# Attention weights of seven of ten source tiles: ScalarE prepares the bent row, VectorE multiplies it by the counts

## The diff under test

`RAISED = 7`: for source tiles 0 to 6 ScalarE computes max(fall / s_tall - 1, 0) (Relu with a column as scale and a bias of -1) and writes it into `hn`, whose normalised inputs have been read by then; VectorE adds 1 and multiplies by the counts in a single instruction over 128x896. For these tiles s_tall holds the inverse, and s_gain takes it up: exp(s_up / SLOPE) in place of exp(s_up). Tiles 7 to 9 stay as before, as three instructions of 128x128.

```diff
--- before.py
+++ after.py
@@ -43,6 +43,7 @@
 HOTS_BEFORE = (0, *accumulate(TILES))
 AHEAD = 63
 CELL_SETS = 4
+RAISED = 7
 LANES_MADE = (2, 3, 4, 4, 5, 5, 5, 6, 6, 6, 7, 7, 7, 7, 8, 8, 8, 8, 8, 8)
 OPENING = 14
 SLOW = 5
@@ -211,12 +212,14 @@
         s_peak = sb("s_peak", [P, 1], F32)
         s_back = sb("s_back", [P, 1], F32)
         s_tall = sb("s_tall", [P, NT], F32)
+        below_one = sb("below_one", [P, 1], F32)
         s_low = sb("s_low", [P, 1], F32)
         s_flat = exp_b
         ab_col = sb("ab_col", [P, 1], F32)
 
         xn = sb("xn", [P, NT, P], F32)
         hn = sb("hn", [P, NT, P], F32)
+        raised = hn.rearrange("p i o -> p (i o)")
         hT = sb("hT", [P, NP], F32)
         w_gat = sb("w_gat", [P, P + 2], F32)
         b_cols = sb("b_cols", [P, P], F32)
@@ -285,7 +288,7 @@
                   "w_T w_sb bias_sb hn stats var rstd norm lanes "
                   "h_T h_sb b_cols proj_ps proj folded Wh_ps Wh s_ps s_rows d_ps s_dst s_peak s_up bent fallen s_fall s_gain gained")
         E1 = sems("e_", "sq link bound scale bias wide w_T w_sb spread rows_ps rows")
-        K = sems("k_", "cellw pair slot evac digits countT absent counted excess rowmax logit "
+        K = sems("k_", "raised cellw pair slot evac digits countT absent counted excess rowmax logit "
                  "lmax shift exps probs probT probsb agg denom recip attn")
         G = sems("g_", "a_ps aS gates rz z uu vv n dd ee h turn")
         T = sems("t_", "ps full hi lo")
@@ -427,7 +430,8 @@
             g.iota(iota[:], pattern=[[1, CELLS]], base=0, channel_multiplier=0, **kw).then_inc(C.iota, 1)
             g.memset(zero16[:], 0.0).then_inc(C.const, 1)
             g.memset(power[:], -0.5).then_inc(C.const, 1)
-            g.memset(few[:], 1.0 - BASE).then_inc(C.const, 1)
+            g.memset(few[:], 1.0 - BASE)
+            g.memset(below_one[:], -1.0).then_inc(C.const, 1)
             g.memset(ones[:], 1.0).then_inc(C.const, 1)
             g.memset(Wh[:, :, P:P + 1], 1.0).then_inc(C.const, 1)
             for n, run in groupby(range(NS), lambda w: LANE_PART * LANES_MADE[w // 2] - TILES[w]):
@@ -601,11 +605,21 @@
                 a.copy(wT[:, W_EDGE:NWT], psD.rearrange("p (t o) -> p t o", o=P)).then_inc(E1.w_sb, 1)
 
             def gains():
-                a.activation(s_gain[:], s_up[:], ACT.Exp).then_inc(S0.s_gain, 1)
+                a.activation(s_gain[:, 0:RAISED], s_up[:, 0:RAISED], ACT.Exp, scale=1.0 / SLOPE)
+                a.activation(s_gain[:, RAISED:], s_up[:, RAISED:], ACT.Exp).then_inc(S0.s_gain, 1)
                 act.wait_ge(S0.s_gain, 1)
                 for i in range(NT):
                     last = a.activation(Wh[:, i], Wh[:, i], ACT.Copy, scale=s_gain[:, i:i + 1])
                 last.then_inc(S0.gained, 1)
+
+            def raises(n):
+                act.wait_ge(S0.fallen, 1)
+                if n >= 1:
+                    act.wait_ge(K.probs, n)
+                for i in range(RAISED):
+                    last = a.activation(raised[:, i * P:(i + 1) * P], fall[:, n * P:(n + 1) * P], ACT.Relu,
+                                        bias=below_one[:, 0:1], scale=s_tall[:, i:i + 1])
+                last.then_inc(K.raised, 1)
 
             def turn(J):
                 if there(J - 1):
@@ -616,6 +630,8 @@
                     score_row()
                 if there(J - 3):
                     attn_out(J - 3, J - 3)
+                if there(J - 2):
+                    raises(J - 2)
                 if there(J):
                     evac(J, 0)
                 if 2 * J + 4 < NW:
@@ -635,7 +651,8 @@
                 act.wait_ge(S0.s_fall, 1)
                 act.wait_ge(S0.d_ps, 1)
                 a.activation(fall[:], smallf[:, 0:NP], ACT.Relu, bias=s_back[:, 0:1], scale=RISE).then_inc(S0.bent, 1)
-                a.activation(s_tall[:], s_up[:], ACT.Exp, scale=RISE / SLOPE)
+                a.activation(s_tall[:, 0:RAISED], s_up[:, 0:RAISED], ACT.Exp, scale=-RISE / SLOPE)
+                a.activation(s_tall[:, RAISED:], s_up[:, RAISED:], ACT.Exp, scale=RISE / SLOPE)
                 act.wait_ge(S0.bent, 1)
                 a.activation(fall[:], fall[:], ACT.Exp, scale=-1.0).then_inc(S0.fallen, 1)
 
@@ -741,9 +758,11 @@
 
 
             evac(NT - 1, 1)
+            raises(NT - 2)
             attn_out(NT - 3, NT - 3)
             attention_in(0, 0)
             counts_out(NT - 1, count_sum[:, NT - 1:NT])
+            raises(NT - 1)
             attn_out(NT - 2, NT - 2)
             first_gates(0)
             excesses(NT - 1)
@@ -820,7 +839,8 @@
             with act.If(flag):
                 act.sem_inc(K.probsb, NT)
                 act.wait_ge(Z.weights, 1)
-                a.activation(s_gain[:], s_up[:], ACT.Exp, scale=-1.0).then_inc(S0.s_gain, 1)
+                a.activation(s_gain[:, 0:RAISED], s_up[:, 0:RAISED], ACT.Exp, scale=-1.0 / SLOPE)
+                a.activation(s_gain[:, RAISED:], s_up[:, RAISED:], ACT.Exp, scale=-1.0).then_inc(S0.s_gain, 1)
                 act.wait_ge(S0.s_gain, 2)
                 for i in range(NT):
                     last = a.activation(Wh[:, i], Wh[:, i], ACT.Copy, scale=s_gain[:, i:i + 1])
@@ -982,9 +1002,12 @@
                     dve.wait_ge(S0.fallen, 1)
                 if n >= 2:
                     dve.wait_ge(K.agg, n - 1)
-                for i in range(NT):
-                    last = v.scalar_tensor_tensor(weights(n)[:, i * P:(i + 1) * P], fall[:, n * P:(n + 1) * P],
-                                                  s_tall[:, i:i + 1], count[:, i * P:(i + 1) * P], ALU.max, ALU.mult)
+                for i in range(RAISED, NT):
+                    v.scalar_tensor_tensor(weights(n)[:, i * P:(i + 1) * P], fall[:, n * P:(n + 1) * P],
+                                           s_tall[:, i:i + 1], count[:, i * P:(i + 1) * P], ALU.max, ALU.mult)
+                dve.wait_ge(K.raised, n + 1)
+                last = v.scalar_tensor_tensor(weights(n)[:, 0:RAISED * P], raised[:, 0:RAISED * P], 1.0,
+                                              count[:, 0:RAISED * P], ALU.add, ALU.mult)
                 last.then_inc(K.probs, 1)
 
             def slow_row_max(J):
```

## What the kernel has to compute

```python
Wh = h @ W.T + b_W
s_s = Wh @ a_src
s_d = Wh @ a_dst
e = jax.nn.leaky_relu(s_s[src] + s_d[dst] + a_b[0], ALPHA)   # ALPHA = 0.2
ex = jnp.exp(e - m[dst])                                     # m: segment max of e over dst
attn = ex / denom[dst]                                       # denom: segment sum of ex
h_prime = segment_sum(attn[:, None] * Wh[src], dst)
```

## Baseline

| | value |
|---|---|
| time, median of 3 runs | 425.48 us (425.25 to 427.06) |
| the profiled execution: time, span | 426.4 us, 424.4 us |
| share of the span busy: TensorE, VectorE, ScalarE, GpSimd | 87%, 63%, 35%, 24% |
| 80 to 100 us: TensorE, VectorE, ScalarE busy of 20 us | 15.88, 19.79, 9.11 |
| 100 to 120 us: the same | 16.62, 19.25, 9.80 |
| 120 to 140 us: the same | 17.52, 17.02, 11.33 |
| digit_words, VectorE, 128x512 fp32 of two inputs (L1137) | 690 ns each |
| VectorE before read_digits (L975), 60 to 160 us, waiting for the copies on ScalarE | 5.4 us in all |
| ScalarE before its copy of the edge weights (L601), waiting for TensorE | 3.6 us |
| ScalarE, evac(9, 1): start | 140.93 us |

### One profiled run, no edit

One profiled execution on the slowest core, in us unless ns is written; L12 is line 12 of the kernel. 1 busy time (PEld: TensorE's weight loads), 2 busy tenths in 40 slices (PEclk: granted clock), 3 DMA queues, 4 the chain that ended last, 5 costly groups with the idle time before them and its releaser, 6 DMA issues.

```text
span 424.4 us, 6625 instructions
## 1 busy us (share of the span) xinstructions
PE 367.2 (87%) x2057; PEld 247.0 (58%) x2057; DVE 265.5 (63%) x797; ACT 150.5 (35%) x333; POOL 100.6 (24%) x139
## 2 busy tenths in 40 slices
PE   1479758878798978888999999999999999999993
PEld 0457434656555866533557574756746575747792
DVE  6899958899989548686274544444443545434144
ACT  3354565444454535533122231322322232213021
POOL 3101100000000001010477400777003774007300
PEclk9999987999989989999999999999999999999997
DMA  5200000000000000112224201133202242012200
GB/s 146 73 1 2 0 2 1 2 1 2 2 1 2 0 2 0 49 51 102 73 53 151 81 34 74 45 105 100 87 2 93 58 148 87 26 74 52 56 14 23
DMA packets 14498, 19.88 MB, mean 47 GB/s; under 512 B 2591, under 2 KB 7728, under 8 KB 14460
## 3 DMA queue, kind: packets, MB, share of 16 engines
q1 hardware_dynamic: 10276, 12.90, 8.6%
q0 software_dynamic: 2912, 5.97, 5.7%
q10 hardware_dynamic: 1272, 0.54, 0.5%
HBM read 8.27 MB, written 11.13 MB: 46 GB/s over the span
## 4 chain that ended last, share of the span: by engine, by line
PE 69%; DVE 18%; issue 5%; ACT 4%; DVEq 2%; POOL 1%; DMA 0%; SPq 0%; ACTq 0%; POOLq 0%
PE small L1626 28%; PE big L1608 7%; PE small L1505 6%; PE big L1468 6%; DVE scores L986 3%; DVE cell_hot L967 3%; PE small L1482 3%; PE small L1647 2%; PE small L1660 2%; PE big L1571 1%; DVEq L967 1%; PE small L1571 1%; PE small L1562 1%; PE small L1573 1%; DVE digit_words L1137 1%
## 5 line engine op out<-in xcount | busy, mean ns | idle before, releaser
L1626 PE MATMUL small<-nibbles,store 128*128 128x384 fp8e4 (+1 forms) x640 | 125.8, 353 | 1.6 <-DVE store L1141 0.8
L482 POOL DMA_INDIRECT scores<-messages,w_gat x91 | 87.9, 966 | 120.5 <-DMA messages<-store 94.0
L1626 PEld LDWEIGHTS small<-nibbles,store 128*128 128x128 f16 x640 | 62.3, 98 | 64.6 <-issue 7.5
L967 DVE TENSOR_SCALAR cell_hot<-iota,cell_w,fields 128x320 bf16<-128x320 f16 x231 | 64.9, 358 | 0.9 <-issue 0.3
L1468 PE MATMUL big<-cell_hot,store 128*128 128x320 bf16 x231 | 44.8, 331 | 15.2 <-DVE cell_hot L967 12.9
L740 ACT CAST store<-digit_words 128x512 f16<-128x512 f32 x40 | 24.6, 618 | 81.6 <-DVE digit_words L1137 81.6
L1137 DVE TENSOR_TENSOR digit_words<-big,edge_rows 128x512 f32<-128x512 f32 x40 | 27.4, 690 | 40.0 <-PE big L1608 40.0
L1468 PEld LDWEIGHTS big<-cell_hot,store 128*128 x231 | 31.6, 145 | 26.1 <-issue 23.3
L1608 PE MATMUL big<-wT,h 128*128 128x512 f32 x80 | 38.6, 599 | 2.3 <-ACT h L736 2.3
L468 POOL TENSOR_TENSOR rstd<-var_e,power 128x2 f32<-128x2 f32 x5 | 3.5, 694 | 135.8 <-DVE var_e L1125 135.8
L1080 DVE SCALAR_TENSOR_TENSOR cell_hot<-rz,cell_hot 128x256 f32<-128x256 f32 (+2 forms) x29 | 11.0, 380 | 36.1 <-ACT cell_hot L711 36.1
(11 more groups left out here) (262 smaller groups left out, 489.5 us busy)
## 6 DMA issues: line engine op xcount, KB each, us to landing
messages<-store SPq DMA_DIRECT2D x40, 256.0 KB, 2.0
scores<-messages,w_gat POOLq DMA_INDIRECT x91, 2.6
xn<-in_x SPq DMA_DIRECT2D x1, 576.0 KB
out<-xn SPq DMA_DIRECT2D x4, 128.0 KB
store<-in_edge_attr SPq DMA_DIRECT2D x1, 256.0 KB
wn<-in_L_gnn_W_edge SPq DMA_DIRECT2D x1, 256.0 KB, 6.3
wn<-in_L_gnn_Wi ACTq DMA_DIRECT2D x1, 192.0 KB, 3.8
wn<-in_L_gnn_Wh_g ACTq DMA_DIRECT2D x1, 192.0 KB, 6.0
```

The source lines that it names most:

```text
L482: g.indirect_dma_start(out=rows16[:, u].rearrange("p a f -> p (a f)"), out_offset=None, in_=table_rows[s % 2][:], in_offset=bass.IndirectO ...
L967: last = v.tensor_scalar(half_hot[:, (before + q) % RING], iota[:, b * HALF:(b + 1) * HALF], cell_w[:, j % CELL_SETS, bass.ds(tile, 1)], f ...
L1626: last = mm(bank[:, 0:w], m16[s % 2][:, i, t, part], A8[:, t % 2, i, lo:lo + w, t // 2], start=(i == 0 and part == 0 and t == 0), stop=(i ...
```

## Expected

The prediction took a loop over three engines as the bound, set by whichever wait ends last. Its terms, 1.2 + 1.4 + 0.9 - 0.4 = 3.1 us saved, gave 422.4 us, range 419.8 to 425.2 us.

## Measured

The edit hardly moved the run time (-0.31%).

The changed kernel takes 424.61 us (median of 15 runs, 423.24 to 425.91) against 425.8 us for the kernel before (15 runs). The ratio is 0.9969, 95% interval 0.9954 to 0.9983, or 1.3 us less. A second series on another occasion gave 0.9955 (0.9939 to 0.9971), or 1.9 us less. The forecast was 3.1 us less. The profiled execution after took 424.14 us, its span is 422.1 us.

What follows compares the result with a forecast made beforehand.

Steps and rivals of the forecast that it cites:

- the cost of ScalarE: Seven added 128x128 ScalarE instructions a tile, put at 2.1 us from ten such taking 3.0 us.
- a later ScalarE: Charge of 0.4 us against the gains, for ScalarE running later in turn 2 and two small exponentials.
- ScalarE's room: In the turn of the profile rows, the seven would run from about 124.8 to 127.0 us, when VectorE needs them.
- turns 3 and 4: More one-hots make VectorE the bound there; 0.5 to 0.9 us gained each, 1.4 us together.
- turns 5 to 9: TensorE waited only 0.28 us for weigh; some 0.3 us gained each, less at low clock, 1.2 us together.
- the end: weigh(9), the last tile's weights, lies on the path in full before first_front; 0.9 us gained.
- the 8.7 us saved on VectorE: weigh falls to about 1.85 us, 0.87 us less a tile over ten tiles; most isn't on the path.
- The wide instruction: VectorE's one instruction over 896 columns in weigh, estimated at 1.0 to 1.1 us from narrower forms.
- The forecast's strongest way to a slower time: ScalarE's extra 2.1 us in turns 2 and 3 delays copies, edge weights and counts: 427.7 us; slower by over 0.5%, 0.08.

Runs made afterwards that it cites:

- VectorE's part of the change alone: Changed kernel, but ScalarE makes the seven results for destination tile 0 only and later tiles reuse them, with wrong weights; 421.25 us, ratio 0.989.
- the second trace of the kernel before: The kernel before run and traced once more with no edit; 425.82 us, ratio 1.0.
- moving ten scalings off the way of one copy: Kernel before with only the block gains(), ten ScalarE scalings of Wh, moved from the end of turn 1 behind evac(2, 0); 422.29 us, ratio 0.9909.

## Looking back

### Why the prediction was wrong

The direction was right and the size was not: 3.1 us were forecast, 1.3 us measured (1.9 us in a second series). Some names first: in each turn VectorE splits the digits of one destination tile and then makes the weights of the tile before it (weigh, ten source tiles), for which ScalarE now prepares seven of the ten; TensorE sums the digits and then multiplies the weights with Wh (aggregate).

**The step that failed is the cost of ScalarE.** The forecast gave the seven new instructions 2.1 us a destination tile, said that they would be done "just as VectorE comes to need them", and charged 0.4 us for a later ScalarE in all. They took 2.8 us, and VectorE's wide instruction waited 6.0 us for them in ten tiles. With 4.7 of these 6.0 us taken away (ScalarE makes only the first destination tile, later ones reuse it) the kernel took 421.25 us, a ratio of 0.989, for 0.9969 and 0.9955 in the two series of the changed kernel: late results of ScalarE cost 2.8 to 3.4 us, not 0.4. This is the main cause of the small gain.

**Why 2.8 us.** The 2.1 us came from instructions with one column operand (a scale), 0.30 us from one to the next. The new ones have two, a scale and a bias, and stand 0.40 us apart; one of them lasts 485 ns where the other lasts 388 ns. The trace of the kernel before had a row of the right kind, ten instructions of the same shape with a scale and a bias, at 4.0 us for ten:

```profile
L535 ACT ACTIVATE hn<-xn,nmr,rstd 128x128 f32<-128x128 f32 x10 | 4.0, 493 | 0.0
```

The Trainium skill, "ScalarE: Activation LUTs", section "What ACT_TABLE_LOAD costs", gives 186 ns plus 0.833 ns an element with immediates, 93 ns more for each column operand, and 93 ns of overlap between neighbours. An estimate by that page for 128 columns is 386 ns with one and 479 ns with two, so the trace agrees (388 and 485 ns).

**The duration alone.** With five raised tiles, 2.0 us of ScalarE, the kernel took 421.03 us and VectorE waited 0.3 us in all. With ScalarE making two more that nobody reads, the wait was 2.6 us and the time 422.66 us, 1.3 us more by the ratios (0.9878, 0.9909). Had the seven taken the 2.1 us of the forecast, each wait would have been up to 0.7 us shorter; by that estimate 1.7 of the 6.0 us would be left, most of it in turns 2 and 3 (1.25 and 1.55 us as measured). No run shows this.

**The place.** The forecast read ScalarE's room from turn 8, where the seven start 0.5 us before VectorE's digits, and took it for all turns. In turn 8 the start was right, and VectorE's wait of 0.64 us is the duration alone. In turn 3 ScalarE first does the normalising copy of tile 0 (attn_out), which waits for reciprocals that VectorE makes directly before its digits, so that the seven start 0.4 us behind the digits. That turn grew from 10.78 to 11.58 us. With the seven placed ahead of attn_out in turn 3 only, the turn was 9.95 us; the time was 0.7 us lower by the medians, within the noise, with one more turn at half clock in the trace. With that order in every turn the kernel took 421.9 us, 2.7 us less than the changed one. The place and the duration share the loss, and their costs can't be added: either one mended brings most of it back.

Two other explanations can be ruled out. The seven never stood idle in front of their first one (0.0 us in the trace), so it isn't the buffer, which is free only once the weights before it are made, that held them back. And with the seven made but unread, and weigh as before, the ratio was 1.0008: it isn't what else ScalarE does that is late.

**The room on VectorE was rated too low, which hid some of the error.** The forecast had 3.5 us for an on-time ScalarE (1.4 in turns 3 and 4, 1.2 in turns 5 to 9, 0.9 at the end). VectorE's part of the change alone gave 4.7 us (5.1 us from trace to trace): 1.43 us in turns 3 and 4, 2.5 us in turns 5 to 9, 1.25 us at the end. So 3.0 us too little were charged for ScalarE and 1.2 us too little were credited to VectorE; that the sum was off by only 1.8 us is in part luck. For turns 5 to 9 the forecast took TensorE's idle time in front of aggregate, 0.28 us a turn. At full clock a turn became 0.54 to 0.68 us shorter instead. From digits to aggregate it takes 3.11 us for 3.56: the first matmul of aggregate starts 0.17 us before the modelled end of the digit sums, where it started 0.28 us behind it. The rest lies in the windows that follow. At the end the forecast counted weigh of the last tile alone.

**Right:** that most of the 8.7 us saved on VectorE isn't on the path. Leaving out weigh for eight tiles, 21.7 us of VectorE, gave 5.8 us. The wide instruction was estimated at 1.0 to 1.1 us and took 1.09 us. The forecast's strongest way to a slower time, that ScalarE's extra work pushes its own copies back, didn't come: with that work alone the ratio was 1.0008.

**The sum from the traces.** Against the second trace of the kernel before, the changed one had turn 3 0.80 us longer, turns 4 and 5 0.58 and 0.68 us shorter (there the seven were in time), turns 6 and 7 0.02 and 0.07 us longer, turn 2 and turns 8 and 9 0.07, 0.11 and 0.34 us shorter, and the end 0.50 us shorter. That is 1.39 us less, next to the 1.3 us of the runs. Against the terms of the forecast: turns 5 to 9 gave 1.04 us for 1.2, the end 0.50 us for 0.9, and turns 3 and 4 took 0.22 us more where 1.4 us were to be gained. So most of the miss sits in turn 3. The first pair of traces shows 2.3 us, of which 1.6 us is one aggregate at half clock in the trace before (4.01 us, and 2.40 us when the kernel was traced again).

**Open.** The digit sums of turn 7 ran at half the clock in all traces of the kernel before and of the changed one, 3.66 to 4.02 us for 2.34, and at full clock in every trace with five raised tiles. Four other versions had such a stretch in turn 5, one of them in turn 7 as well. It costs 1.3 to 1.7 us where it falls: with the seven first in every turn, turn 5 took 9.64 us with it and 8.25 us without, turn 7 9.92 us with it and 8.22 us without (the two traces differ in where the gains on Wh stand). Some of what the five tiles gained over the seven is this (turn 7 is 1.65 us shorter from trace to trace), and so is some of the 5.8 us without weigh, which had no such stretch from turn 3 on. What decides the turn wasn't found.

### What to carry to other kernels

When work moves from a full engine to one with room, the room is a matter of when, not of how much: find for each turn what the receiving engine does right before, and what that waits for. Look at the first turns and the last one separately, as the steady turn can be the kindest. Take the cost of an instruction from a row with the same operands (it was in the trace), and try a smaller share before the largest: five of ten tiles was 0.8% faster than seven. And look at long waits nearby first; moving ten scalings off the way of one copy was worth more (0.91%) than the change (0.31 and 0.45% in two series).

### What the runs showed of the hardware

- A second column operand costs a ScalarE instruction of 128x128 fp32 about 0.1 us: 485 ns and 0.40 us apart with scale and bias, 388 ns and 0.30 us apart with the scale alone. The kernel before has it too, in an instruction that was there already: 493 ns and 0.40 us apart with scale and bias.
- TensorE's granted clock falls to its lower level, 1.2 of 2.4 GHz, after it has stood idle, or has been idle in part. In the kernel before TensorE ended its work at 59.0 us and waited 5.51 us for the digits of tile 1; the granted clock was 1.00 from 58 to 60 us, 0.82 from 60 to 62 us and 0.50 from 62 to 68 us, and the digit sums took 4.10 us instead of 2.34. In turn 7 it was 0.50 from 116 to 118 us, after TensorE had been busy for 2.0 of the 4 us before. The same order of work can meet it or not: the aggregate of tile 9 took 4.01 us in one trace of the kernel before and 2.40 us in another. The Trainium skill, "TensorE: Matmul & The Clock Gate", section "What's actually happening", has two states, 1.2 and 2.4 GHz, set by recent activity and varying from run to run; the traces agree with both (0.50 and 1.00 granted, 4.01 and 2.40 us).
- Adding 28 us of ScalarE work next to VectorE in the same stretch slowed neither VectorE's instructions of weigh (345 ns each with and without) nor the kernel (ratio 1.0008).
